# Cross-attention and soft mixture of experts on eight cores: the second half of each own-exponential remainder moves from GpSimd to VectorE

**Profiler page.** How to read it: one execution, slowest core, us unless ns; L and a number is a source line. 1 busy time by engine, 2 the same in 40 slices (tenths; PEclk the granted TensorE clock), 3 DMA queues, 4 the chain that set the end, 5 groups by cost and what they waited for, 6 DMA issues and landing times.

```text
span 365.8 us, 8650 instructions; the slowest of 8 cores (358.0 to 365.8 us)
## 1 busy us (share of the span) xinstructions
PE 333.3 (91%) x3109; PEld 268.7 (73%) x3109; DVE 298.8 (82%) x526; ACT 270.9 (74%) x603; POOL 272.6 (75%) x299
## 2 busy tenths in 40 slices
PE   4786889999998899989779799999999999999995
PEld 3646768777776657657657678878878878888774
DVE  2779897989889679999886989878888888888823
ACT  2655877587464377996878878988988888888860
POOL 4245279869999745988677987998978978968850
PEclk9996899999999999999989999999999999999999
DMA  6999231105053438997350528008026044062001
GB/s 155 255 274 219 65 30 31 30 20 98 2 115 60 87 59 219 295 219 134 60 110 4 193 67 251 10 2 261 1 65 198 1 143 118 2 216 45 2 0 59
DMA packets 65845, 38.21 MB, mean 104 GB/s; under 512 B 40860, under 2 KB 65239, under 8 KB 65547
## 3 DMA queue, kind: packets, MB, share of 16 engines
q1 hardware_dynamic: 65785, 37.65, 42.3%
q10 hardware_dynamic: 18, 0.00, 0.0%
HBM read 26.53 MB, written 0.52 MB: 74 GB/s over the span
## 4 chain that ended last, share of the span: by engine, by line
PE 64%; DVE 12%; POOL 6%; issue 6%; ACT 5%; DMA 4%; SPq 1%; DVEq 0%; ACTq 0%; POOLq 0%
PE log_ps L1193 26%; PE slot_ps L1210 11%; PE out_ps L1241 6%; PE misc_ps L1227 4%; DMA r_x<-in_x 4%; POOL r_diff L479 3%; PE slot_ps L1153 2%; PE slot_ps L1157 2%; PE misc_ps L1153 2%; PE misc_ps L1157 2%; ACT r_diff L565 2%; DVE r_at L957 2%; PE out_ps L1090 2%; PE log_ps L1135 1%; PE out_ps L1113 1%
## 5 line engine op out<-in xcount | busy, mean ns | idle before, releaser
L1193 PE MATMUL log_ps<-r_phi,r_x 128*128 128x256 f16 x1152 | 134.2, 274 | 9.5 <-DVE r_at L957 9.5
L1193 PEld LDWEIGHTS log_ps<-r_phi,r_x 128*128 128x128 f16 x1152 | 112.7, 98 | 26.6 <-issue 12.4
L517 POOL TENSOR_TENSOR r_gate<-r_at 128x512 f32<-128x512 f32 x64 | 83.2, 1301 | 20.7 <-ACT r_at L696 20.6
L941 DVE TENSOR_REDUCE r_attn<-log_ps 128x256 f32<-128x768 f32 x64 | 61.0, 954 | 16.0 <-PE log_ps L1193 15.1
L957 DVE SCALAR_TENSOR_TENSOR r_at<-r_attn,log_ps 128x768 f32<-128x768 f32 x64 | 60.8, 951 | 2.2 <-POOL r_gate L517 0.6
L949 DVE SCALAR_TENSOR_TENSOR r_ctx<-r_at,r_ctx 128x256 f32<-128x256 f32 x64 | 51.5, 810 | 9.1 <-ACT r_ctx L710 7.6
L696 ACT ACTIVATE r_at<-r_at 128x768 f32<-128x768 f32 x64 | 53.2, 833 | 2.0 <-DVE r_at L957 0.7
L525 POOL TENSOR_TENSOR r_ctx<-r_gate 128x256 f32<-128x256 f32 x64 | 49.5, 777 | 6.3 <-DVE r_ctx L949 5.4
L531 POOL TENSOR_TENSOR r_diff<-r_cut,r_diff 128x256 f16<-128x256 f32 x64 | 44.5, 700 | 8.9 <-ACT r_diff L718 8.7
L1210 PE MATMUL slot_ps<-r_diff,r_own 128*128 128x256 f16 x384 | 50.3, 274 | 0.0
L1210 PEld LDWEIGHTS slot_ps<-r_diff,r_own 128*128 128x128 f16 x384 | 37.0, 98 | 7.9 <-issue 2.9
(11 more groups left out here) (144 smaller groups left out, 597.4 us busy)
## 6 DMA issues: line engine op xcount, KB each, us to landing
r_w<-in_L_ffn_W SPq DMA_DIRECT2D x8, 2048.0 KB, 9.6
r_x<-in_x SPq DMA_DIRECT2D x7, 512.0 KB, 13.7
r_own<-in_L_ffn_phi SPq DMA_DIRECT2D x1, 2048.0 KB, 15.8
r_diff<-in_L_ffn_b SPq DMA_DIRECT2D x32, 64.0 KB, 6.7
r_w<-in_L_xattn_W_qv SPq DMA_DIRECT2D x1, 1024.0 KB, 11.6
r_x<-in_x SPq DMA_DIRECT2D x4, 128.0 KB, 3.6
out<-r_x SPq DMA_DIRECT2D x4, 128.0 KB, 1.8
r_w<-in_ctx SPq DMA_DIRECT2D x1, 308.0 KB
```

The source lines that it names most:

```text
L517: pool.tensor_tensor(pair_sum[:, s % 2], e[:, 0:2], e[:, 2:4], ALU.add).then_inc(pair_ready, 1)
L941: dve.tensor_reduce(top[:, s % 2], diffs_ps[s % 2].rearrange("p b n -> p n b"), AX.X, ALU.max).then_inc(diff_top, 1)
L1193: last = pe.matmul(diffs_ps[s % 2][:, b - 1], dxt[:, g, xs, t, h], phh[:, ws, h, c * CW:c * CW + CW], start=(n == 0 and h == 0), stop=(n = ...
```

**Timings so far.**

| | us |
|---|---|
| median of 4 runs (lowest to highest) | 374.54 (365.43 to 383.09) |
| profiled execution, its own time | 367.77 |
| its span on the slowest core (core 7) | 365.8 |
| spans of the eight cores | 358.0 to 365.8 |

**Computes.**

```
def reference(x, ctx, w_sim, b_sim, W_qv, b_qv, phi, W, b):
    x = x + xattn(layernorm(x), ctx, w_sim, b_sim, W_qv, b_qv)
    h = layernorm(x)                                      # (4, 1024, 256)
    logits = einsum('bmd,dnp->bmnp', h, phi)              # n = 64 experts, p = 32 slots
    dispatch = softmax(logits, axis=0)                    # over the batch
    combine = softmax(logits.reshape(4, 1024, 2048), -1)  # over the slots: the "own" exponentials
    slots = einsum('bmd,bmnp->bnpd', h, dispatch)
    y = einsum('bnpd,nde->bnpe', slots, W) + b[None, :, None, :]
    return x + einsum('bnpd,bmnp->bmd', y, combine)
```

**Modification.**

`own_low` of VectorE now makes both pieces, one behind the other; `own_low` of GpSimd and its four calls are gone. The places of the four calls in VectorE's list are as before, and so is all else.

```diff
@@ gpsimd
-            def own_low(t):
-                pool.wait_ge(own_hi_ready, OWN_PIECES * (t + 1))
-                pool.wait_ge(own_lo_ready[0], t + 1)
-                pool.tensor_tensor(own_halves[LO][t][:, OW:2 * OW], own_regions[t][:, OW:2 * OW], own_halves[HI][t][:, OW:2 * OW],
-                                   ALU.subtract).then_inc(own_lo_ready[1], 1)
...
-            totals(1); sums(2); weights_low(2); totals(2); own_low(0); sums(3); weights_low(3); totals(3); sums(4)
-            totals(4); sums(5); weights_low(4); totals(5); own_low(1); weights_low(5); sums(6); sums(7); totals(6)
-            weights_low(6); sums(8); totals(7); own_low(2); totals(8); sums(9); sums(10); weights_low(7); totals(9)
-            weights_low(8); own_low(3); totals(10); weights_low(9); sums(11); weights_low(10); totals(11); sums(12)
+            totals(1); sums(2); weights_low(2); totals(2); sums(3); weights_low(3); totals(3); sums(4)
+            totals(4); sums(5); weights_low(4); totals(5); weights_low(5); sums(6); sums(7); totals(6)
+            weights_low(6); sums(8); totals(7); totals(8); sums(9); sums(10); weights_low(7); totals(9)
+            weights_low(8); totals(10); weights_low(9); sums(11); weights_low(10); totals(11); sums(12)
@@ vector
             def own_low(t):
-                dve.wait_ge(own_hi_ready, OWN_PIECES * t + 1)
-                dve.tensor_tensor(own_halves[LO][t][:, 0:OW], own_regions[t][:, 0:OW], own_halves[HI][t][:, 0:OW],
-                                  ALU.subtract).then_inc(own_lo_ready[0], 1)
+                for k in range(OWN_PIECES):
+                    piece = slice(k * OW, k * OW + OW)
+                    dve.wait_ge(own_hi_ready, OWN_PIECES * t + k + 1)
+                    if k > 0:
+                        dve.wait_ge(own_lo_ready[k - 1], t + 1)
+                    dve.tensor_tensor(own_halves[LO][t][:, piece], own_regions[t][:, piece], own_halves[HI][t][:, piece],
+                                      ALU.subtract).then_inc(own_lo_ready[k], 1)
```

**Outcome.** The edit cost 1.4% of the run time.

| | us |
|---|---|
| before, undisturbed executions | 365.43 to 366.63 |
| changed, undisturbed executions | 369.91 to 371.94 |
| ratio, with its 95% interval | 1.0137 (1.0108 to 1.0166) |
| changed, median of all 7 runs | 382.47 |

The change makes the kernel 1.4% slower, about 5.0 us of 366. The median of all seven is higher because in four of them one or two pairs of cores ran at a lower granted clock (0.91 to 0.92), as in three of the ten executions of the kernel before, and the ratio leaves these out; in the profiled execution cores 0 and 1 were such a pair (380.6 us), so another core is read here.

What follows compares the result with a forecast made beforehand. The prediction took VectorE to bound the kernel from 137 to 165 us. Moved work of 3.0 us less 1.6 us of GpSimd's relief made about 1.5 us slower on 367.8 us, so 369 us, range 364 to 381 us.

Steps and rivals of the forecast that it cites:

- VectorE bounds the kernel from 137 to 165 us, and what is lost before 200 us isn't made good: Lead-in: VectorE busy 27.59 of 28 us; TensorE busy 148 of 150 us from 200 to 350 us, so losses stay.
- Each moved subtraction stands directly behind the first, at a price of 1.2 us: VectorE's list: four more subtractions of 1.22 us, 4.9 us in all, each directly behind the one it already makes.
- The moved work costs 3.0 us, at 1.2 us a piece: VectorE, 137 to 165 us: two or three pieces count 1.2 us each, 2.4 to 3.7 us; the fourth meets idle time.
- GpSimd's relief gives back 1.6 us: GpSimd's queue: 1.55 us once at 148 us, before the sum of exponentials; the other three subtractions 0 to 0.3 us.
- The strongest way to the other side is that GpSimd's blocks set the pace, with about 362 us: Loop of sums, logarithms and weights: GpSimd's 2.1 us blocks set the pace, 8.5 less 3 us won; no separate chance.
- The low transposes can start sooner, which gives nothing: Low halves' transposes: some microseconds sooner, but the last product reads them only behind the last tile near 200 us; nothing.

**Why the prediction was wrong.**

The kernel became 1.4% slower (1.0137, 1.0108 to 1.0166), from about 366 to about 371 us. **The main cause is a wait that the change makes: VectorE asks for ScalarE's second high half right behind the first, and ScalarE makes it up to 4.4 us later in its own order.** VectorE, which leads this stage, stood still for 4.4 us in all, 3.9 us more than before, and the cuts that free TensorE's banks were held up. With the same work on VectorE, but the second pieces put where the halves are ready, the kernel took 1.0027 (0.9983 to 1.0071) of the time before; with ScalarE's two halves made together, 0.998 (0.9921 to 1.004). So the wait is worth 1.1% to 1.6%, 4.0 to 5.7 us, which is all or most of the loss. It isn't the only cost: the moved work costs about as much, but what GpSimd gives back nearly pays for it.

The prediction, point by point:

- *VectorE bounds the kernel from 137 to 165 us, and what is lost before 200 us isn't made good.* Right. Before, VectorE was busy there for 27.59 of 28 us, though 1.9 us of this was the stall of one addition beside a subtraction of GpSimd. From 200 to 350 us both kernels keep TensorE busy for 148 of 150 us.
- *Each moved subtraction stands directly behind the first, at a price of 1.2 us.* This step failed, in the wait that it left out. The piece has an input of its own, and the diff shows it: the wait is for `OWN_PIECES * t + k + 1`. In the order of ScalarE's calls the second high half of tile 1 (`own_high(1, 1)`) is seven calls behind the first. The prediction looked at the work and not at when its input is there. The sum had no term for it; the runs give 4.4 us: with GpSimd's subtractions left out, the kernel took 1.0003 of the time before when VectorE waited for the second high half, and 0.9882 when it didn't.
- *The moved work costs 3.0 us, at 1.2 us a piece.* Too little. The changed kernel less the one with GpSimd's subtractions left out and the wait put in is 1.0137 - 1.0003 = 1.3%, 4.9 us; the two kernels with the work moved but the wait taken away, less the one with only the subtractions left out, give 3.6 and 5.3 us. One reason is the price: 1.22 us was the least time of a piece, but the second piece of tile 0, issued while an addition of GpSimd ran, took 2.10 us, and VectorE's subtractions grew from 5.1 to 11.6 us, by 6.5 us instead of 4.9. How the cost divides among the four tiles isn't shown, as no run moved the work alone.
- *GpSimd's relief gives back 1.6 us.* Too little. With GpSimd's four subtractions left out, these low pieces not made at all and the low transposes reading the high halves, the kernel took 0.9882 (0.9787 to 0.9977) of the time, 4.3 us less, at a median of 361.3 us. The medians of the cores' spans give 3.5 us (356.5 against 360.0). The prediction counted GpSimd's own queue. It overlooked that VectorE's `log_sums` also stood still beside these subtractions: 2.27 us for an instruction of 0.42. The row of these instructions before the change hints at it: 810 ns on average, 410 at the least.
- *The strongest way to the other side is that GpSimd's blocks set the pace, with about 362 us.* It didn't come about. The relief alone brings the kernel to 361.3 us, but that is half of the 8.5 us of GpSimd's subtractions, and the moved work and the wait took back twice that.
- *The low transposes can start sooner, which gives nothing.* Not tried by itself, and part of what the relief was measured to give may be this.

The sum as measured, of 366 us: relief -4.3, moved work +4.9, wait +4.4, together +5.0 us, where the prediction had -1.6, +3.0 and nothing, about +1.5 us. The parts have wide intervals, the relief's above all, and the moved work's is the total less the other two, so that they add up is no test; by the cores' spans they are -3.5, +4.2 and +4.1. The direction held, and the three executions of 369.9 to 371.9 us lie in the range of 364 to 381 us; the median of all seven, 382.5 us, lies above it.

One finding keeps this from being simple. The same wait put into the kernel *before* cost 0.2% (1.0016, 0.9979 to 1.0054), though VectorE stood for 2.65 and 2.16 us. In that kernel the late VectorE issued `log_sums` just ahead of GpSimd's subtraction, in 0.41 us instead of 2.27: the wait took the place of a stall. Its second wait likewise went with a shorter `log_sums`, 1.17 us instead of 1.97. The change took out the stalls and put in the waits, so neither of its effects is seen by itself in its total.

The rows show the stall; a reason for it stands in the Trainium skill, "SBUF — State Buffer", section "Who interferes with whom": a VectorE instruction with two inputs in SBUF and a GpSimd instruction that reads SBUF exclude each other, and the first to be issued holds the ports to its end. The traces agree. `log_sums`, with both inputs in SBUF, issued 0.14 us behind GpSimd's subtraction ended 0.28 us after it, and issued 0.05 us ahead of another it took 0.41 us, and the subtraction 2.37 us instead of 2.13; `cuts`, one of whose inputs is in PSUM, kept its 0.95 us throughout.

**What to carry to other kernels.**

When work is put on another engine, ask not only how long it takes there but when its inputs are ready at that place of the new engine's list: in a list in fixed order one input that comes late holds up all that stands behind, and on the leading engine most of that wait can be lost time (here 4.4 us for waits of 5.0). Ask too what will run beside it there: the time it takes at best (1.22 us here) isn't the time it takes beside another engine's work (up to 2.10 us). Look also for instructions whose mean time is far above their least: their excess can be a stall beside the engine that is being relieved, and is part of the gain. A wait that costs nothing in one kernel can cost nearly its full length in the next, when the stall that it hid behind is gone, so a cost tested alone has to be tested beside the rest of the change too.

**What the runs showed of the hardware.**

- A VectorE addition of 128x256 with both inputs in SBUF, 0.41 to 0.43 us at its shortest, took 2.27 us where GpSimd's subtraction of 2.13 us had started 0.14 us sooner. Over the span this line lost 5.1 us of busy time when GpSimd's four subtractions went (51.5 to 46.4 us on core 7). Its mean of 730 ns there is still far above its least.
- The same happens to a VectorE subtraction of 128x1024, 1.22 us at its shortest: issued some 0.3 us behind the start of GpSimd's addition of 1.31 us it took 2.10 us.
- It goes the other way too. In the kernel with GpSimd's subtractions left out, GpSimd's addition issued 0.45 us behind VectorE's first low piece took 1.59 us, where the same addition took 0.72 in the next step (timeline of GpSimd, slowest core; the piece of VectorE started at 151.68):

```profile
152.13 1.59 POOL L518 TENSOR_TENSOR r_ctx<-r_gate 128x256 f32<-128x256 f32 x1
...
156.01 0.72 POOL L518 TENSOR_TENSOR r_ctx<-r_gate 128x256 f32<-128x256 f32 x1 [0.43 <-DVE r_ctx L942]
```

So work moved from GpSimd to VectorE can still hold up a GpSimd instruction that is due beside it.
